# Latent attention on TensorE: the transposes of the next sequence's keys and queries one head later

## The diff under test

Two numbers change: TensorE issues the transposes of the next sequence's keys at h = 4 in place of 3, and of its queries at h = 6 in place of 5. At both places the scores and the values of that even h stand ahead of them in its list. The list of ScalarE and that of VectorE stay as they are.

```diff
@@ -2060,9 +2060,9 @@
                 sw_gates_turn_pe(pe, p, 0, 0, p.bk[1])
             count_from(p, phase)
         if ahead >= 1:
-            if h == 3:
+            if h == 4:
                 at_keys_pe(pe, p, b + 1)
-            elif h == 5:
+            elif h == 6:
                 at_queries_pe(pe, p, b + 1)
             if 7 <= h < NH - 1:
                 for f in range(2 * (h - 7), 2 * (h - 6)):
```

## The computation

```python
cos, sin = _cos_sin(s, d_model)
ct_q = x @ Wd_q_w + Wd_q_b
qt_c = heads(ct_q @ Wu_q_w + Wu_q_b)
qt_r = heads(_rope(ct_q @ Wq_r_w + Wq_r_b, cos, sin))
query = qt_c + qt_r
ct_kv = x @ Wd_kv_w + Wd_kv_b
kt_c = heads(ct_kv @ Wu_k_w + Wu_k_b)
kt_r = heads(_rope(x @ Wk_r_w + Wk_r_b, cos, sin))
key = kt_c + kt_r
value = heads(ct_kv @ Wu_v_w + Wu_v_b)
attn = jnp.einsum('bhqd,bhkd->bhqk', query, key) / scale
attn = jax.nn.softmax(attn, axis=-1)
out = jnp.einsum('bhqk,bhkd->bhqd', attn, value)
out = out.transpose(0, 2, 1, 3).reshape(b, s, d_model)
return out @ Wo_w + Wo_b
```

## Where the time went without the edit

| what | value |
|---|---|
| median of 3 runs | 1954.42 us |
| the profiled execution's own time | 1952.13 us |
| its span | 1950.4 us |
| its mean granted TensorE clock | 0.892 |
| PE busy over the span | 1628.5 us, 83% |
| DVE busy over the span | 1230.5 us, 63% |
| ACT busy over the span | 689.6 us, 35% |
| L1990, the scores of two heads (4 matmuls), from 1343.01 us | 0.50 us |
| L2003, the values of two heads (8 matmuls), from 1343.44 us | 1.06 us |
| L158, transposes of x for b + 2, from 1344.43 us | 0.44 us |
| L2022, the normalised output turned back, from 1347.18 us | 0.44 us |
| L2279, the maximum's reduction on VectorE, x256 | 162.1 us, mean 686 ns |
| DVE idle before L2279, until PE's L1976 | 139.6 us |

### Profiler output for the unedited kernel

How to read it: one execution, slowest core, us unless ns; L and a number is a source line. 1 busy time by engine, 2 the same in 40 slices (tenths; PEclk the granted TensorE clock), 3 DMA queues, 4 the chain that set the end, 5 groups by cost and what they waited for, 6 DMA issues and landing times.

```text
span 1950.4 us, 35739 instructions
## 1 busy us (share of the span) xinstructions
PE 1628.5 (83%) x9980; PEld 1234.4 (63%) x9981; DVE 1230.5 (63%) x3877; ACT 689.6 (35%) x1296; POOL 590.5 (30%) x927
## 2 busy tenths in 40 slices
PE   4759993889893599649999978888888888999999
PEld 3649992455552599638788865545445544788888
DVE  4547885466654488737677755666665564567675
ACT  1115551222120355313333323554545444333333
POOL 3544675567755266633123010000000000000000
PEclk9859996898895799869999986999989888899999
DMA  6111212000100112142342300000000000242422
GB/s 222 38 54 50 61 52 70 22 23 29 34 18 30 58 56 59 45 121 82 88 114 81 97 23 1 1 1 0 0 0 0 0 0 1 64 127 65 112 84 71
DMA packets 89693, 100.23 MB, mean 51 GB/s; under 512 B 13427, under 2 KB 60404, under 8 KB 89205
## 3 DMA queue, kind: packets, MB, share of 16 engines
q1 hardware_dynamic: 78134, 79.50, 14.5%
q0 software_dynamic: 8192, 16.79, 2.8%
q10 hardware_dynamic: 3264, 2.75, 0.5%
HBM read 77.24 MB, written 21.76 MB: 51 GB/s over the span
## 4 chain that ended last, share of the span: by engine, by line
PE 62%; DVE 14%; POOL 9%; issue 8%; ACT 3%; DMA 1%; SPq 1%; POOLq 1%; DVEq 1%; ACTq 0%
PE bk L1195 8%; PE bk L693 6%; PE bk L2003 6%; PE bk L1171 4%; PE bk L1172 4%; PE bk L1173 4%; PE bk L686 3%; PE bk L1976 3%; POOL sb_sb_ L566 3%; POOL xs L397 2%; PE bk L1990 2%; DVE sb_sc L2279 2%; PE bk L1927 2%; PE bk L675 2%; PE bk L677 2%
## 5 line engine op out<-in xcount | busy, mean ns | idle before, releaser
L125 POOL TENSOR_TENSOR sb_ln_ve<-sb_ln_mv,sb_eps 128x2 f32<-128x2 f32 (+1 forms) x48 | 14.5, 301 | 906.3 <-DVE sb_ln_mv L117 906.2
L1247 ACT ACTIVATE sb_sb_<-bk 128x512 f32<-128x512 f32 (+1 forms) x224 | 134.1, 598 | 340.7 <-PE bk L1173 318.9
L2279 DVE TENSOR_REDUCE sb_sc<-bk 128x2 f32<-128x512 f32 x256 | 162.1, 686 | 140.0 <-PE bk L1976 139.6
L1195 PEld LDWEIGHTS bk<-sb_wd,sb_sc 128*128 128x128 f32 (+1 forms) x1792 | 234.6, 192 | 19.9
L1195 PE MATMUL bk<-sb_wd,sb_sc 128*128 128x128 f32 (+1 forms) x1792 | 235.9, 275 | 0.0
L2175 ACT ACTIVATE sb_sa<-bk 128x512 f32<-128x512 f32 x256 | 149.1, 598 | 152.3 <-PE bk L1990 150.9
L1355 DVE TENSOR_TENSOR sb_sc<-sb_sb_,bk 128x512 f32<-128x512 f32 (+1 forms) x224 | 153.9, 687 | 68.7 <-ACT sb_sb_ L1247 28.2
L2003 PE MATMUL bk<-sb_sa,sb_sb_ 128*32 128x256 f32 x1024 | 157.4, 433 | 0.0
L693 PE MATMUL bk<-sb_w2c,sb_sb_ 128*128 x1152 | 152.1, 275 | 0.0
L693 PEld LDWEIGHTS bk<-sb_w2c,sb_sb_ 128*128 128x128 f32 x1152 | 140.0, 192 | 0.1
L566 POOL DMA_INDIRECT sb_sb_<-ys,sb_take_row x128 | 124.3, 971 | 42.9 <-issue 34.4
(11 more groups left out here) (305 smaller groups left out, 3481.0 us busy)
## 6 DMA issues: line engine op xcount, KB each, us to landing
sb_w1l_f<-wdr SPq DMA_DIRECT2D x48, 256.0 KB, 3.9
sb_sc<-xs SPq DMA_DIRECT2D x144, 64.0 KB, 1.8
ys<-sb_sc SPq DMA_DIRECT2D x36, 256.0 KB, 2.3
sb_w1l_f<-wdr SPq DMA_DIRECT2D x32, 224.0 KB, 4.3
sb_w1l_f<-wdr SPq DMA_DIRECT2D x32, 128.0 KB, 4.6
sb_g2b<-wdr SPq DMA_DIRECT2D x16, 256.0 KB, 5.2
sb_w1l_f<-wdr SPq DMA_DIRECT2D x16, 192.0 KB, 3.6
sb_c2b<-wdr SPq DMA_DIRECT2D x16, 192.0 KB, 4.7
```

What stands on the lines that cost most here:

```text
L1195: ins = pe.matmul(bank[:, j * P:(j + 1) * P], p.hT[0:m, c % HRING, j * P:(j + 1) * P], p.wd[0:m, c * D:(c + 1) * D], start=(c in (0, NSH) ...
L1247: act.activation(p.sg[0:m, c % 2, :], p.bk[c % 2][0:m, :], ACT.Silu).then_inc(p.silu_d.sem, 1)
L2279: dve.tensor_reduce(p.at_m[:, t, :].rearrange("p (q r) -> p q r", r=HQ)[:, q:q + 2, pair % HQ], p.bk[SEARCH_BANKS[f % 3]][:].rearrange("p ...
```

## On the chip

New time over old: 1.0318, so slower.

The changed kernel takes 2010.3 us (median of 10 runs, 1993.49 to 2018.89) against 1945.93 us of the kernel before (median of 10 runs in the same session). The ratio is 1.0318, with a 95% interval from 1.0284 to 1.0351: slower, by about 64 us. The profiled execution took 2012.79 us, its span is 2011.0 us against 1950.4, and its mean granted TensorE clock 0.863 against 0.892.

A forecast was written before the change was run, and what follows sets the result against it. The prediction took the kernel as bound where TensorE and ScalarE take turns, in one chain with little slack. Fifteen elements times 1.1 us gave 16 us; it expected 1968 us, 0.7% slower, range 1952 to 1981.

The forecast's parts named there:

- fills no idle time: TensorE's 1.56 us wait for the keys: scores 4 and 5 can't use it, as exponential 3 ends only at 1342.30.
- two waits of TensorE on ScalarE: Ahead of scores 6 and of the search: ScalarE's key and query copies exposed; search 1.5 us late.
- The delay handed on per element: From scores 8 through search, projection and next key parts: nearer 1.1 than 1.5 us, 16 us over fifteen elements.
- as stretches of low clock shift: TensorE's clock: shifting low stretches given, with delay perhaps absorbed in the search, as reason for the range 1952 to 1981 us.
- the rival: Freed scores 4 and 5 keep ScalarE ahead, low-clock stretches rarer, near 1940 us; chance of over 0.5% faster 0.09.

## Review

### Why the prediction was wrong

The measured slowdown, 64 us, is in two parts that come from one thing: behind the scores of heads 4 and 6, the transposes of keys and queries are finished so late that ScalarE's copies of them stand in TensorE's way. About 25 us are the exposed time itself. With extra, unread transposes keeping TensorE's clock up in both kernels, the changed one took 1949.9 us and the one before 1924.4, 25.6 us apart. The other 39 us, the larger part and so the main cause, are TensorE running more often at 1.2 in place of 2.4 GHz: for 193 us of fourteen elements after and 89 us before. These transposes (39 in each of thirteen elements) gave the changed kernel 60.4 us back (2010.3 to 1949.9, the low time from 193 to 7 us), and 28 of them in the same elements gave the kernel before 20.7; the difference of the two is 39.7 us.

Point by point:

- The prediction said that the move fills no idle time and opens two waits of TensorE on ScalarE. That was right, and its times were near. It put the scores of head 4 at 1342.30 us, and in the trace after, shifted by the 19.92 us between the two traces, they stand at 1342.36; those of head 6 at 1346.0 (1346.10); the start of the search at 1349.45 (1349.58). With ScalarE's copies also put one head later, and TensorE's list as in the changed kernel, the kernel took 1959.6 us and a full-clock element 28.83 us in place of 29.83. So most of the cost is the scores waiting behind those copies, and not the transposes' place in TensorE's own list as such; the search still waits 0.74 us for its copies there.
- The delay handed on per element was mis-sized. The prediction took it as 1.1 us, since it let the scores of head 8 start with the end of exponential 7, at 1350.05. In the trace after, on the scale of the trace before, that exponential does end at 1350.02. But in TensorE's list the first two search steps and the first matmuls of x for the sequence after next (L1900) stand ahead of scores 8. In the trace after, the search starts at 1369.50 us and scores 8 at 1370.57, 1.07 us behind it. So scores 8 move by as much as the search: 1.67 us, not 1.1. Over fifteen elements that is 25 us, not 16. This alone would have left the time near 1971 us (1945.9 and 25), inside the predicted range of 1952 to 1981.
- The step that failed is "as stretches of low clock shift": the clock was taken as scatter around the sum, with no term of its own, and the only one-sided role given to it was in the rival, where the earlier start of the scores of head 4 would make the low clock rarer. They did start 0.65 us earlier (1342.36 in place of 1343.01), but the low clock became commoner: the stretches at the low level grew by 104 us in fourteen elements, for 39 us of time. With unread transposes in the changed kernel's rests a full-clock element took as long as without them (29.85 us against 29.83), the granted clock of the stretch rose from 0.80 to 0.99, and 60.4 us came back.
- The page "TensorE: Matmul & The Clock Gate" of the Trainium skill says, under "A second HAM failure mode: psum-queue depth-cycling", that in another kernel frequent very short idle times between groups of matmuls made the clock swing between its two levels. The traces agree: no wait of TensorE in these elements is longer than 2.1 us, and the clock fell in thirteen of the fourteen until the rests were filled.
- By the rule that the same page of the Trainium skill applies under "HAM oscillation — how this bites in real kernels", that throttled time costs half of itself, an estimate would be 52 us for the 104. Measured were 39, and the measurement decides. Slower matmuls that use up TensorE's waits explain little of the gap: the rests of the fourteen elements come to 88.0 us, where fourteen elements at full clock would have 93.4, and to 64.6 against 67.8 before. The rest of the gap stays open.
- Another theory, that the longer rest ahead of the scores of head 4 alone sets the clock down, does not hold. With only the keys moved that rest is 2.09 us, and the kernel took 1958.8 us, 13 above its kernel before.
- Nor does the low clock simply grow with TensorE's rest. With only the queries moved, a full-clock element rests about 6.2 us in place of 4.84, yet the low level came to 80 us in the run that was profiled (1962.8 us), below the 89 us before; the four runs of that kernel took 1963 to 2011 us in two groups. With ScalarE's copies one head later an element rests about 5.7 us and the low level came to 85 us. Of the kernels without filler whose traces were kept, only the one with both moves and the copies left where they were shows more than 110 us.
- What stays open is which set of rests makes the clock fall in a given element. The rests inside the search are the same in both kernels, for instance 0.77 us for VectorE, yet low stretches began there 5 times before and 12 times after. Filler outside the search alone left eight of fourteen elements falling there (1982.3 us). With filler outside and inside the search no low stretch began in any of the thirteen elements that held it, in either kernel. So filling the rests in all these places ends the falls; that each rest has a price of its own is not shown.

### What to carry to other kernels

When work of one engine is moved behind other work in its list, follow the copy on the other engine behind it, and every instruction between the wait and the next item that counts, since a list in order hands the whole delay on. Then ask what the new rests do to TensorE's clock: here 1.65 us more time in an element of 28 us, all of it rest, came with another 39 us of low clock over the kernel, more than the rests themselves. The low clock did not grow in proportion to the rests, so it has to be measured, and its price stated as a risk of its own. A cheap test is to fill the rests with unread transposes. Where the full-clock element keeps its length, as here (29.83 and 29.85 us), what comes back is clock, and what stays is schedule.

### What the runs showed that was not expected

Work that is thrown away made the tuned kernel faster: with 28 unread transposes in each of thirteen elements the kernel before went from 1945.1 to 1924.4 us, ratio 0.9888 (0.9831 to 0.9946), and its four runs lay within 2 us. The falls of the clock can also keep to the elements' rhythm. With only the keys moved, nine elements in a row at the end took 30.66 to 30.77 us, where a full-clock element takes 28.78: in each the clock fell about 23.5 us behind the projection's start. Each of these falls lasted about 7 us and cost 2 us; in the changed kernel one that began 20.3 us behind the projection's start lasted about 17 us and cost 5 us (35.13 us in place of 29.83). So how often the clock falls does not tell the price; how long it stays low has to be read as well.
